# First edge stage of a graph network: four banks for the sums, one pair of banks for the edge weights, another order of the steps

## The chip, the core and the metric

The kernel runs on one NeuronCore of a Trainium2 chip. The core has TensorE (PE, matmuls), VectorE (DVE), ScalarE (ACT), GpSimd (POOL), SyncE (SP, which here only issues DMAs) and 16 DMA engines. TensorE can write only to PSUM, which has eight banks of 128 partitions x 512 fp32. The metric is the device time of one execution in microseconds (us), the median of several runs.

## The reference

A two-layer network on a graph of 3125 nodes with 256 features and 53125 edges:

```
xn = layernorm(x)
x = x + segment_sum(edge_weight * (xn @ filters)[src_of_edge], row_of_edge) + L0_mix(xn)
x = x + L0_ffn(layernorm(x))
xn = layernorm(x)
x = x + L1_gnn(xn, edge_attr_8, edge_attr_4, ...) + L1_mix(xn)
x = x + L1_ffn(layernorm(x))
```

The first sum over edges gathers one row of xn per edge, multiplies it by the edge's weight and adds it to the row of its node (the product with `filters` comes after the sum). `L1_gnn` needs, for each edge, 256 edge weights that depend on the edge's 8 attributes alone:

```
h = silu(edge_attr @ fc_w1 / sqrt(8))
h = silu(h @ fc_w2 / sqrt(64))
w = h @ fc_w3 / sqrt(64)          # four parts of 64, each later multiplied by an entry of edge_attr_4
```

## The kernel before

The kernel is a row of stages, each a block with one hand-written instruction stream for each engine, and waits on semaphores between them. The first stage sorts the edges by bucket (half a tile of nodes) into 464 tiles of 128 edges. The stage of this change, `first_edges`, does two things side by side for these tiles: the first sum over edges, and the edge weights of the second layer, which it stores in DRAM for a later stage.

**The sums, tile j.** GpSimd gathers 128 rows of 256 values (`gather_rows`, L590) into one of 16 slots of `g`; at every eighth tile it waits until the sums of the tile eight places back are done (L589). ScalarE multiplies the rows by the edge weight (`weigh`, L711). VectorE builds one-hot matrices for four tiles at a time (`one_hots`, L750). TensorE multiplies one-hot and rows (`sums`, L829, four matmul instructions) into bank 0 or 1, by turns. VectorE adds that bank to the bucket's row of `acc` in SBUF (`add`, L768); it first loads the bucket's number into a register.

**The edge weights.** Tiles come in groups of four (g_), octets of eight (o) and rounds of sixteen (i). Once a round ScalarE copies the attributes of 16 tiles (`attributes`), TensorE transposes them (`turn`, bank 5) and ScalarE copies them back (`turned`). For each octet TensorE runs `layer1` and `layer2` into banks 4 and 5 and ScalarE applies silu after each. For each group TensorE runs `weights` in two pairs (L818) into two banks: 2 and 3 for even groups, 6 and 7 for odd ones. VectorE empties each of the two banks with a multiply into `wout` (`evacuate`, L757), and SP stores the group (L671). `weights` of a group waits until the group two before it is emptied (L820).

**The order.** Each engine's stream is written out by hand for 16 tiles (VectorE, SP: `each_round`, one round in the loop body) or 32 tiles (TensorE, ScalarE: `two_rounds`). With `u` the tile in its round, `at` its place in the octet: TensorE runs `layer2` of the next octet ahead of the sums of tile 0, `weights` of the next group ahead of tiles 2 and 3, `turn` ahead of u = 3, `layer1` of the octet after next ahead of tile 5, and `weights` of the group after that ahead of tiles 6 and 7. VectorE empties a group's banks behind the adds of the second and third tile of that same group. Nothing is reordered at run time: an engine that waits holds all that stands behind it.

The sums of a tile may start when the add that last read their bank is done. The semaphore `s_acc` counts the clearing of `acc` as one, so the line

```
wait(pe, s_acc, j)
```

lets the sums of tile j start once the add of tile j-2 is done.

Of the kernel before, what the change touches and what calls it, by code (L numbers as in the profile page):

```python
# [9 lines left out]
ALU = mybir.AluOpType  # L10
# [3 lines left out]
P = 128  # L14
# [18 lines left out]
MUL = 64  # L33
# [90 lines left out]
def wait(engine, sem, value):  # L124

    if not (isinstance(value, int) and value <= 0):
        engine.wait_ge(sem, value)
# [447 lines left out]
def flat(buffer, t):  # L575

    return buffer[:, bass.ds(t, 1), :].rearrange("p o f -> p (o f)")
# [42 lines left out]
def first_edges(c, acc):  # L620
# [4 lines left out]
    with ExitStack() as ctx:  # L625
# [29 lines left out]
        s_wt = c.sem("e0_s_wt")  # L655
        s_wev = c.sem("e0_s_wev")
        s_wd = [c.sem(f"e0_s_wd{k}") for k in range(GR)]
        block = ctx.enter_context(nc.Block())
        rec = c.rec

# [22 lines left out]
        @block.scalar  # L683
        def _(act):
            def attributes(r, k):
                wait(act, s_tp, r - 1)
                nc.scalar.copy(attr[:, k % 2, :].rearrange("p (j b) -> p j b", j=UN),  # L687
                               rec[:, bass.ds(r * UN, UN), R_ATTR:R_ATTR + NB]).then_inc(s_at, 1)

            def turned(r, k):  # L690
                act.wait_ge(s_tp, r + 1)
                wait(act, s_l1, r * 2 - 2)
                nc.scalar.copy(attr_t[:, k % 2, :], bank[5][:, 0:P]).then_inc(s_att, 1)

            def layer1(o, k):
                act.wait_ge(s_l1, o + 1)
                wait(act, s_l2, o - 1)
                for e in range(2):
                    r = nc.scalar.activation(h1[:, k % 2, e * 2 * P:(e + 1) * 2 * P], bank[4 + e][:, 0:2 * P], ACT.Silu,
                                             scale=float(NB) ** -0.5)  # L700
                r.then_inc(s_h1, 1)

            def layer2(o, k):
                act.wait_ge(s_l2, o + 1)
                wait(act, s_wt, o * 2 - 2)
                for e in range(2):
                    r = nc.scalar.activation(h2[:, k % 2, e * 2 * P:(e + 1) * 2 * P], bank[4 + e][:, 2 * P:], ACT.Silu,
                                             scale=float(MUL) ** -0.5)
                r.then_inc(s_h2, 1)

            def weigh(i, j, u):  # L711
                act.wait_ge(s_got[u], i * 16 + 16)
                nc.scalar.activation(g[:, u, 0:D], g[:, u, 0:D], ACT.Copy,  # L713
                                     scale=flat(rec, j)[:, R_W:R_W + 1]).then_inc(s_weighed, 1)

            def body(parity):
                def tile(i, u, last):
                    half, at = u // OCT, u % OCT
                    o = i * 2 + half
                    left = 1 - half if last else 2  # L720
                    if not (last and u == UN - 1):
                        weigh(i + (u + 1) // UN, i * UN + u + 1, (u + 1) % UN)
                    if at == 0 and left >= 1:
                        layer2(o + 1, half + 1)
                    if u == 1 and not last:
                        attributes(i + 1, parity + 1)
                    if u == 4 and not last:
                        turned(i + 1, parity + 1)
                    if at == 6 and left >= 2:
                        layer1(o + 2, half)  # L730
                return tile

            act.wait_ge(s_rec, 16)
            attributes(0, 0)
            turned(0, 0)
            layer1(0, 0)
            layer2(0, 0)
            layer1(1, 1)
            weigh(0, 0, 0)
            act.wait_ge(s_rest, 16)  # L740
            two_rounds(act, body)

        @block.vector
        def _(dve):
            v = nc.vector
            v.memset(acc[:, :, :], 0.0).then_inc(s_acc, 1)  # L746
            dve.wait_ge(s_rec, 16)
            v.tensor_copy(c.dst_all[:, 0:SOON], rec[:, 0:SOON, R_DST]).then_inc(s_list, 1)

            def one_hots(j, u):  # L750

                v.tensor_tensor(oh[:, u % (2 * OG):u % (2 * OG) + OG, :],
                                bcast(c.iota[:, :].unsqueeze(1), [P, OG, MB]),
                                bcast(rec[:, bass.ds(j, OG), R_LOCAL:R_LOCAL + 1], [P, OG, MB]),
                                ALU.is_equal).then_inc(s_oh, 1)

            def evacuate(i, g_, k, h):  # L757

                if h == 0:
                    dve.wait_ge(s_wt, g_ + 1)  # L760
                    if not (isinstance(i, int) and i == 0):
                        dve.wait_ge(s_wd[k], i * 16)
                src = bank[(2 if k % 2 == 0 else 6) + h][:, :].rearrange("p (t b f) -> p t b f", t=2, b=2)
                by = rec[:, bass.ds(g_ * GM + h, 3), :][:, 0:3:2, R_SH:R_ONE + 1:R_ONE - R_SH]
                v.tensor_tensor(wout[:, k, h:h + 3:2, :].rearrange("p t (b f) -> p t b f", b=2), src,  # L765
                                bcast(by.unsqueeze(3), [P, 2, 2, 2 * MUL]), ALU.mult).then_inc(s_wev, 1)

            def add(i, u):  # L768
                j = i * UN + u
                b = dve.value_load(c.bucket_of[0:1, bass.ds(j, 1)], min_val=0, max_val=NK)  # L770
                dve.wait_ge(s_mm, j + 1)
                dve.wait_ge(s_acc, j + 1)
                v.tensor_tensor(flat(acc, b), flat(acc, b), bank[u % 2][:, 0:P + 1], ALU.add).then_inc(s_acc, 1)  # L773

            def tile(i, u, last):
                j, g_, k, at = i * UN + u, i * GR + u // GM, u // GM, u % GM
                if at == 0 and not (last and u == UN - OG):
                    one_hots(j + OG, u + OG)
                add(i, u)
                if at == 1:  # L780
                    evacuate(i, g_, k, 0)
                if at == 2:
                    evacuate(i, g_, k, 1)

            one_hots(0, 0)
            dve.wait_ge(s_rest, 16)
            v.tensor_copy(c.dst_all[:, SOON:], rec[:, SOON:, R_DST]).then_inc(s_list, 1)
            each_round(dve, tile)

        @block.tensor  # L790
        def _(pe):
# [25 lines left out]

            def weights(g_, k, pair):  # L818
                if pair == 0:
                    wait(pe, s_wev, g_ * 2 - 2)  # L820
                col = (k % 2 * 2 + pair) * P
                for h in range(2):
                    half = slice(h * MUL, h * MUL + MUL)
                    r = mm(bank[(2 if k % 2 == 0 else 6) + h][:, pair * 4 * MUL:(pair + 1) * 4 * MUL],  # L824
                           h2[half, k // 2 % 2, col:col + P], w3[half, :], start=True, stop=True)
                if pair == 1:
                    r.then_inc(s_wt, 1)

            def sums(i, j, u):  # L829
                pe.wait_ge(s_weighed, j + 1)  # L830
                if u % OG == 0:
                    pe.wait_ge(s_oh, i * (UN // OG) + u // OG + 1)
                wait(pe, s_acc, j)
                for side in range(2):
                    at = slice(side * MB, (side + 1) * MB)
                    r = mm(bank[u % 2][at, 0:P + 1], oh[:, u % (2 * OG), :], g[:, u, side * P:(side + 1) * P + 1],  # L836
                           start=True, stop=True)
                r.then_inc(s_mm, 1)

            def body(parity):  # L840
                def tile(i, u, last):
                    half, at, j = u // OCT, u % OCT, i * UN + u
                    o, g_ = i * 2 + half, i * GR + half * 2
                    left = 1 - half if last else 2
                    if at == 0 and left >= 1:
                        layer2(o + 1, half + 1)
                    if at in (2, 3):
                        weights(g_ + 1, half * 2 + 1, at - 2)
                    if u == 3 and not last:
                        turn(i + 1, parity + 1)  # L850
                    if at == 5 and left >= 2:
                        layer1(o + 2, half, (parity + 1, i + 1))
                    if at >= 6 and left >= 1:
                        if at == 6:
                            pe.wait_ge(s_h2, o + 2)
                        weights(g_ + 2, half * 2 + 2, at - 6)
                    sums(i, j, u)
                return tile

# [1938 lines left out]
```

## Time and profile before

| | us |
|---|---|
| median of 3 runs | 3088.22 (3078.27 to 3091.76) |
| the profiled execution | 3088.93 |
| its span, first to last instruction | 3087.2 |
| mean granted TensorE clock, share of full speed | 0.805 |

| engine | busy us | share of the span |
|---|---|---|
| TensorE (PE) | 2000.3 | 65% |
| VectorE (DVE) | 1767.9 | 57% |
| GpSimd (POOL) | 1576.0 | 51% |
| ScalarE (ACT) | 976.9 | 32% |

The stage of the change begins at about 640 us, its first gather is issued at 646.0 us, its last at 1267.4 us, and its last add is at 1286.5 us. Shares over the whole span mix stages with different limits, so what follows reads this stage alone: which engine keeps an even pace, who waits for whom, and the granted clock of TensorE, which is either full (2.4 GHz, shown as 1.00) or half (1.2 GHz, 0.50). Lines such as "[1.08 <-DVE acc L773]" in an order of time give the idle time of the engine before that instruction and the instruction that ended it; "issue" is time in which the engine waited for nothing that the profile shows.

### The profile page before, as it was taken

To read this page: it belongs to the slowest core of one execution; us is meant where nothing else is said; L and a number is where in the kernel's file an instruction comes from. 1 tells how busy PE (TensorE), PEld (TensorE's weight loads), DVE (VectorE), ACT (ScalarE), POOL (GpSimd) and SP (SyncE) were. 2 spreads that over 40 slices of the span, in tenths; PEclk is the share of its full clock that TensorE was granted. 3 is DMA by queue.
4 is the path that set the end of the run, shared out by engine and by line. 5 is a ranking of instruction groups with operands and counts; after the bars stand their busy time and mean duration, and the time that the engine had idled before them with its cause. 6 is when DMAs were issued, how large, how long until landed. Compare 5 with 4: busy or idle time off the path is not lost. (4 is left out here: it accounts for less than half of the span.)

```text
span 3087.2 us, 55760 instructions
## 1 busy us (share of the span) xinstructions
PE 2000.3 (65%) x15416; PEld 1437.8 (47%) x15416; DVE 1767.9 (57%) x3504; ACT 976.9 (32%) x3085; POOL 1576.0 (51%) x1526
## 2 busy tenths in 40 slices
PE   5340000058788888789668849995666666648997
PEld 1340000034444444467543428884666666535665
DVE  7630000035555554469459978878999998674332
ACT  1000000034444444224133420005666666312333
POOL 0877777767766666300000026626777776003554
PEclk8555555578987777789789979998999999759999
DMA  4100000046655555500011149967777777042333
GB/s 147 47 6 7 7 7 6 7 165 203 205 191 192 188 191 186 112 8 0 20 31 35 35 98 249 252 156 269 229 229 229 235 228 207 4 168 71 57 57 47
DMA packets 175335, 368.94 MB, mean 120 GB/s; under 512 B 41736, under 2 KB 104443, under 8 KB 172920
## 3 DMA queue, kind: packets, MB, share of 16 engines
q1 hardware_dynamic: 104456, 212.58, 22.3%
q0 software_dynamic: 70768, 155.01, 19.6%
q8 instruction: 54, 0.88, 0.1%
q14 instruction: 57, 0.47, 0.1%
HBM read 259.29 MB, written 108.16 MB: 119 GB/s over the span
## 5 line engine op out<-in xcount | busy, mean ns | idle before, releaser
L590 POOL DMA_INDIRECT g<-z_rows,dst_all x464 | 442.5, 954 | 187.2 <-issue 133.2
L346 POOL DMA_INDIRECT rec_sorted<-rec_in,row x416 | 425.7, 1023 | 201.0 <-issue 130.5
L2046 POOL DMA_INDIRECT e_g<-y_rows,dst_all x348 | 404.0, 1161 | 165.8 <-issue 97.2
L2058 ACT ACTIVATE e_ohs<-e_oh,rec 128x64 f32<-128x64 f32 x1392 | 345.0, 334 | 201.4 <-DVE e_oh L2073 198.3
L2135 PE MATMUL bank<-e_prod,e_oh 128*64 128x128 f32 x928 | 192.2, 291 | 192.5 <-DVE e_prod L2091 192.5
L773 DVE TENSOR_TENSOR acc<-acc,bank 128x129 f32 x464 | 134.5, 290 | 299.8 <-PE bank L836 212.8
L797 PE MATMUL bank<-ident,e_attr 128*128 128x128 f32 x29 | 11.0, 379 | 446.0 <-ACT e_attr L687 446.0
L836 PE MATMUL bank<-g,oh 128*64 128x129 f32 x1856 | 231.4, 338 | 98.2 <-DVE acc L773 75.1
L612 POOL DMA_INDIRECT far<-y_rows,dst_all x116 | 137.5, 1185 | 295.7 <-DVE mx_qt L1776 252.4
L746 DVE MEMSET acc<- 128x6579 f32 x1 | 5.5, 5541 | 438.2 <-issue 438.2
L836 PEld LDWEIGHTS bank<-g,oh 128*64 128x64 f32 x1856 | 114.8, 157 | 249.7 <-issue 130.2
L2091 DVE TENSOR_TENSOR e_prod<-e_w,e_g 128x768 f32<-128x768 f32 x232 | 220.8, 952 | 0.0
L713 ACT ACTIVATE g<-g,rec 128x256 f32<-128x256 f32 x464 | 207.1, 506 | 40.4 <-DMA g<-z_rows,dst_all 39.8
L797 PEld LDWEIGHTS bank<-ident,e_attr 128*128 128x128 f32 x29 | 4.5, 154 | 458.8 <-issue 458.8
L2100 DVE TENSOR_TENSOR acc<-acc,bank 128x256 f32 x464 | 193.3, 417 | 33.0 <-PE bank L2141 14.4
L2136 PE MATMUL bank<-e_prod,e_oh 128*64 128x128 f32 x928 | 209.6, 309 | 0.0
L824 PE MATMUL bank<-ew,e_h 64*128 64x256 f32 x928 | 198.1, 511 | 0.0
L1975 PE MATMUL bank<-mx_work,mx_bd 128*128 128x250 f32 (+1 forms) x832 | 176.0, 369 | 23.5 <-DVE mx_work L1820 23.5
L2135 PEld LDWEIGHTS bank<-e_prod,e_oh 128*64 128x64 f32 x928 | 94.8, 143 | 207.0 <-ACT e_ohs L2058 120.9
L2137 PE MATMUL bank<-e_prod,e_ohs 128*64 128x128 f32 x928 | 186.5, 284 | 0.0
L1975 PEld LDWEIGHTS bank<-mx_work,mx_bd 128*128 128x128 f32 x832 | 154.0, 191 | 42.2 <-DVE mx_work L1820 25.0
L765 DVE TENSOR_TENSOR e_wout<-bank,rec 128x512 f32<-128x512 f32 x232 | 159.5, 688 | 3.2
(431 smaller groups left out, 5087.8 us busy)
## 6 DMA issues: line engine op xcount, KB each, us to landing
w_rows<-e_wout SPq DMA_DIRECT2D x116, 512.0 KB, 3.3
e_w<-w_rows SPq DMA_DIRECT2D x116, 512.0 KB, 4.0
mx_shf<-q_rows SPq DMA_DIRECT2D x192, 125.0 KB, 6.2
e_g<-g_rows SPq DMA_DIRECT2D x29, 512.0 KB
g_rows<-far POOLq DMA_DIRECT2D x14, 1024.0 KB, 8.3
ex_w<-in_L_ffn_W SPq DMA_DIRECT2D x16, 512.0 KB, 10.3
g<-z_rows,dst_all POOLq DMA_INDIRECT x464, 3.3
rec_sorted<-rec_in,row POOLq DMA_INDIRECT x416, 2.1
```

Of the source, the lines that this page charges most:

```text
L346: nc.gpsimd.indirect_dma_start(out=c.rec_dram, out_offset=bass.IndirectOffsetOnAxis(ap=row[0:n, t:t + 1], axis=0), in_=rec_in[0:n, t, :], ...
L590: nc.gpsimd.indirect_dma_start(out=slots[j % UN], out_offset=None, in_=table, in_offset=bass.IndirectOffsetOnAxis(ap=c.dst_all[:, j:j + 1] ...
L713: nc.scalar.activation(g[:, u, 0:D], g[:, u, 0:D], ACT.Copy, scale=flat(rec, j)[:, R_W:R_W + 1]).then_inc(s_weighed, 1)
L824: r = mm(bank[(2 if k % 2 == 0 else 6) + h][:, pair * 4 * MUL:(pair + 1) * 4 * MUL], h2[half, k // 2 % 2, col:col + P], w3[half, :], start ...
L836: r = mm(bank[u % 2][at, 0:P + 1], oh[:, u % (2 * OG), :], g[:, u, side * P:(side + 1) * P + 1], start=True, stop=True)
L1975: mm(bank[i % 2][:, 0:w], bd[:, half, s, :], work[:, i % 2, s * QC:s * QC + w], start=s == 0, stop=False)
L2046: nc.gpsimd.indirect_dma_start(out=g[:, u, :], out_offset=None, in_=c.y_dram, in_offset=bass.IndirectOffsetOnAxis(ap=c.dst_all[:, j:j + 1] ...
L2058: r = nc.scalar.activation(ohs[:, u % 8, d, :], oh[:, u, :], ACT.Copy, scale=flat(rec, j)[:, R_SH + 1 + d:R_SH + 2 + d])
L2091: return v.tensor_tensor(prod[:, u % 8:u % 8 + OG, 1 + 3 * kind:4 + 3 * kind, :], bcast(w[:, u:u + OG, 1 + kind:2 + kind, :], [P, OG, 3, M ...
L2100: v.tensor_tensor(flat(acc, b), flat(acc, b), bank[u % 8][:, 0:4 * MUL], ALU.add).then_inc(s_acc, 1)
L2135: mm(low[:, 0:4:2, :], one, of[:, 0:2, :], start=True, stop=False)
L2136: mm(high[:, 0:4:2, :], one, of[:, 2:4, :], start=True, stop=False)
```

## The change

The sums go round four banks (0, 1, 6 and 7), and wait for the add of tile j-4. The edge weights of every group use banks 2 and 3, and wait until the group before is emptied. On VectorE the emptyings move one group ahead: behind the second and third add of a group the banks of the next group are emptied; those of the first group are emptied ahead of the loop. On TensorE `weights` move from tiles 2, 3, 6, 7 of an octet to tiles 0, 1, 4, 5, `layer2` from 0 to 2, `turn` from u = 3 to u = 5, `layer1` from 5 to 7; on ScalarE the activations move with them.

```
+        sums_bank = [bank[0], bank[1], bank[6], bank[7]]
...
 # ScalarE
-                    if at == 0 and left >= 1:
+                    if at == 2 and left >= 1:
                         layer2(o + 1, half + 1)
...
-                    if u == 4 and not last:
+                    if u == 5 and not last:
                         turned(i + 1, parity + 1)
-                    if at == 6 and left >= 2:
+                    if at == 7 and left >= 2:
                         layer1(o + 2, half)
...
 # VectorE
-                src = bank[(2 if k % 2 == 0 else 6) + h][:, :].rearrange("p (t b f) -> p t b f", t=2, b=2)
+                src = bank[2 + h][:, :].rearrange("p (t b f) -> p t b f", t=2, b=2)
...
-                v.tensor_tensor(flat(acc, b), flat(acc, b), bank[u % 2][:, 0:P + 1], ALU.add).then_inc(s_acc, 1)
+                v.tensor_tensor(flat(acc, b), flat(acc, b), sums_bank[u % 4][:, 0:P + 1], ALU.add).then_inc(s_acc, 1)
...
                 add(i, u)
-                if at == 1:
-                    evacuate(i, g_, k, 0)
-                if at == 2:
-                    evacuate(i, g_, k, 1)
+                if at in (1, 2) and not (last and k == GR - 1):
+                    evacuate(i + (k + 1) // GR, g_ + 1, (k + 1) % GR, at - 1)
 
             one_hots(0, 0)
+            evacuate(0, 0, 0, 0)
+            evacuate(0, 0, 0, 1)
...
 # TensorE
                 if pair == 0:
-                    wait(pe, s_wev, g_ * 2 - 2)
+                    wait(pe, s_wev, g_ * 2)
...
-                wait(pe, s_acc, j)
+                wait(pe, s_acc, j - 2)
...
-                    r = mm(bank[u % 2][at, 0:P + 1], oh[:, u % (2 * OG), :], g[:, u, side * P:(side + 1) * P + 1],
+                    r = mm(sums_bank[u % 4][at, 0:P + 1], oh[:, u % (2 * OG), :], g[:, u, side * P:(side + 1) * P + 1],
...
-                    if at == 0 and left >= 1:
+                    if at in (0, 1):
+                        weights(g_ + 1, half * 2 + 1, at)
+                    if at == 2 and left >= 1:
                         layer2(o + 1, half + 1)
-                    if at in (2, 3):
-                        weights(g_ + 1, half * 2 + 1, at - 2)
-                    if u == 3 and not last:
+                    if u == 5 and not last:
                         turn(i + 1, parity + 1)
-                    if at == 5 and left >= 2:
+                    if at in (4, 5) and left >= 1:
+                        if at == 4:
+                            pe.wait_ge(s_h2, o + 2)
+                        weights(g_ + 2, half * 2 + 2, at - 4)
+                    if at == 7 and left >= 2:
                         layer1(o + 2, half, (parity + 1, i + 1))
-                    if at >= 6 and left >= 1:
-                        if at == 6:
-                            pe.wait_ge(s_h2, o + 2)
-                        weights(g_ + 2, half * 2 + 2, at - 6)
                     sums(i, j, u)
```

## Rows read from the trace of the kernel before

**Rows 1.** Instructions of L590, 640-864 and 864-1268 us: ns min/median/max, first to last start

```profile
L590 POOL DMA_INDIRECT g<-z_rows,dst_all x172: 942/947/1195, 646.0 to 863.0; - x172
...
L590 POOL DMA_INDIRECT g<-z_rows,dst_all x292: 941/947/1077, 864.3 to 1267.4; - x146
...
  PE bank L836: 42.4, 18
```

**Rows 2.** The page's costliest groups: busy us, mean ns | idle before, releaser

```profile
L836 PE MATMUL bank<-g,oh 128*64 128x129 f32 x1856 | 231.4, 338 | 98.2 <-DVE acc L773 75.1
```

**Rows 3.** Windows: busy us (count) of PE, PEld, DVE, ACT, POOL; clock; DMA share; GB/s

```profile
780.00:864.00 84.00, 64.92 (x508) 35.30 (x507) 45.92 (x115) 40.25 (x111) 63.36 (x67) 1.00 0.63 206
864.00:1264.00 400.00, 350.31 (x2186) 189.40 (x2185) 203.73 (x509) 170.03 (x466) 275.06 (x289) 0.77 0.60 186
```

**Rows 4.** Windows of L836 alone: matmuls, weight loads, clock; four matmuls are a tile

```profile
801.69:821.89 20.20, 7.05 (x64) 3.54 (x64) 1.00 0.65 214
864.90:909.30 44.40, 16.40 (x128) 8.16 (x128) 0.77 0.59 189
```

**Rows 5.** Order of time, VectorE, one round at full clock: start, duration, idle before

```profile
801.69 0.29 DVE L773 TENSOR_TENSOR acc<-acc,bank 128x129 f32 x1 [1.09 <-issue]
...
802.67 0.29 DVE L773 TENSOR_TENSOR acc<-acc,bank 128x129 f32 x1 [0.70 <-PE bank L836]
803.00 0.69 DVE L765 TENSOR_TENSOR e_wout<-bank,rec 128x512 f32<-128x512 f32 x1
...
803.99 0.29 DVE L773 TENSOR_TENSOR acc<-acc,bank 128x129 f32 x1 [0.30 <-PE bank L836]
...
804.20 0.68 DVE L765 TENSOR_TENSOR e_wout<-bank,rec 128x512 f32<-128x512 f32 x1
...
805.18 0.29 DVE L773 TENSOR_TENSOR acc<-acc,bank 128x129 f32 x1 [0.29 <-PE bank L836]
...
806.33 0.29 DVE L773 TENSOR_TENSOR acc<-acc,bank 128x129 f32 x1 [0.53 <-PE bank L836]
...
820.01 0.29 DVE L773 TENSOR_TENSOR acc<-acc,bank 128x129 f32 x1 [0.19 <-PE bank L836]
...
821.89 0.29 DVE L773 TENSOR_TENSOR acc<-acc,bank 128x129 f32 x1 [0.85 <-issue]
```

**Rows 6.** Windows around two falls of the clock, columns as in rows 3

```profile
905.30:909.30 4.00, 2.42 (x19) 1.17 (x17) 1.85 (x6) 2.09 (x7) 3.09 (x4) 1.00 0.74 241
909.30:919.50 10.20, 10.10 (x48) 5.55 (x48) 4.53 (x12) 3.69 (x11) 5.99 (x8) 0.50 0.56 188
...
925.80:929.80 4.00, 2.67 (x22) 1.38 (x22) 1.70 (x5) 2.44 (x7) 3.02 (x4) 1.00 0.67 216
```

**Rows 7.** Order of time, TensorE at full clock: weights, sums, second layer, loop head

```profile
896.01 0.70 PE L824 MATMUL bank<-ew,e_h 64*128 64x256 f32 x4
896.64 0.44 PE L836 MATMUL bank<-g,oh 128*64 128x129 f32 x4
897.01 0.70 PE L824 MATMUL bank<-ew,e_h 64*128 64x256 f32 x4
...
902.94 1.13 PE L815 MATMUL bank<-e_h,ew 128*128 128x256 f32 x4
904.00 0.44 PE L836 MATMUL bank<-g,oh 128*64 128x129 f32 x4
...
907.10 0.44 PE L836 MATMUL bank<-g,oh 128*64 128x129 f32 x4 [1.08 <-DVE acc L773]
```

**Rows 8.** The same at half clock

```profile
911.82 1.22 PE L824 MATMUL bank<-ew,e_h 64*128 64x256 f32 x4
912.97 0.70 PE L836 MATMUL bank<-g,oh 128*64 128x129 f32 x4
...
915.38 2.07 PE L815 MATMUL bank<-e_h,ew 128*128 128x256 f32 x4
917.38 1.13 PE L836 MATMUL bank<-g,oh 128*64 128x129 f32 x8
```

More of the change, by code:

```diff
@@ L823, in weights @@
                     half = slice(h * MUL, h * MUL + MUL)
-                    r = mm(bank[(2 if k % 2 == 0 else 6) + h][:, pair * 4 * MUL:(pair + 1) * 4 * MUL],
+                    r = mm(bank[2 + h][:, pair * 4 * MUL:(pair + 1) * 4 * MUL],
                            h2[half, k // 2 % 2, col:col + P], w3[half, :], start=True, stop=True)
```

## The prediction

> **What bounds the kernel now.** I read the shares by slice first, then the stage's waits, then one round in order of time at each clock level. The change touches one stage, the first edge pass, 464 tiles between the first gather at 646.0 us and the last at 1267.4 us [rows 1]. Its wait that looks removable is TensorE standing in front of the sums for VectorE's add: 75.1 us in all [rows 2].
>
> GpSimd is the floor. From 780 to 864 us it issued 67 gathers in 84 us, 1.254 us a gather, with TensorE's clock granted at 1.00 throughout; from 864 to 1264 us it issued 289 in 400 us, 1.384 us each, at a mean clock of 0.77 [rows 3]. GpSimd's wait for TensorE lies nearly all in this second part: 42.4 us [rows 1]. At the floor 464 gathers take 464 x 1.254 = 582 us; from first to last they took 621.4 us. So 39 us is the most that can be won.
>
> VectorE stands right beside that floor. At full clock one round of 16 tiles took 20.20 us [rows 4], against 16 x 1.254 = 20.06 for GpSimd. Its adds are not long (0.29 us), but each starts 1.0 to 1.3 us after the last, because after an emptying of 0.69 the next add comes 0.30 later and after another add 0.69 later. A group of four tiles, add to add, is 806.33 - 801.69 = 4.64 us; the last add of a round to the first of the next is 1.88 where inside a round the same step (with the one-hots between) is 1.15 [rows 5]. That is a loop head of 0.73 us on VectorE. Neither the adds nor the emptyings get fewer in the change.
>
> What separates 20.20 from the later pace is TensorE's clock. From 864.9 to 909.3 us 128 sum matmuls, 32 tiles, took 44.4 us, 22.2 a round [rows 4]. In it the clock alternates between 2.4 and 1.2 GHz, about once a round: in the 84 us in which it stayed up TensorE was busy 64.92 [rows 3]; at the head of a round it was busy 2.42 of 4 us, and the clock was down for the next 10.2 us, with TensorE busy 10.10 of them; a round later it was busy 2.67 of 4 ahead of the next fall [rows 6]. So one fall costs 22.2 - 20.2 = 2.0 us of pace, and 18.25 rounds (292 gathers [rows 1]) of it make 36.5 of the 39 us.
>
> **The change part by part.** *Four sum banks.* The sums of tile j now wait for the add of j-4, not j-2. The 75.1 us of waits go. They are worth nothing by themselves where VectorE sets the pace: the idle moves to the next gate. At the head of a round the old gate showed as 1.08 us in front of the third tile's sums [rows 7].
>
> *One pair of banks for the weights.* This adds a wait. Weights of group g+1 may be written only after both emptyings of group g; before, those of g-1 sufficed, which had long been done. The second emptying now stands behind the add of the third tile of a group, and the next weights stand in TensorE's order at the head of the next group, so behind them queue that group's sums, then ScalarE's next weighing through its layer waits, then the gathers, which need the sums' count. So TensorE can be at most about one tile ahead of VectorE at each group's end, whatever the four banks allow.
>
> What TensorE waits there at 2.4 GHz follows from starts [rows 7]: weights to sums 0.63, sums to the next work 0.37, second layer to sums 1.06. A group with the second layer is 2 x (0.63 + 0.37) + 1.06 + 0.44 + 0.37 = 3.87 us against VectorE's 4.64: it stands still 0.77 us in one piece, and 0.77 + 0.73 = 1.5 us at the loop head. The old order had the same idle in more, smaller pieces. VectorE itself isn't starved: sums of the third tile end 0.15 + 2.0 + 1.06 + 0.44 = 3.65 us after the gate, and its add would start at about 4.64 - 0.21 - 0.69 = 3.74. That leaves 0.1 us, so whatever delays TensorE there is now late in full.
>
> At 1.2 GHz it is late: weights to sums 1.15, sums to weights 0.63, second layer to sums 2.00 [rows 8]. The third tile's sums end 0.15 + 2 x (1.15 + 0.63) + 2.00 + 0.70 = 6.4 after the gate; add, emptying and the way back (0.11 + 0.21 + 0.69 + 0.15) open the next gate at 7.6, while TensorE was ready at 0.15 + 6.89 = 7.0. That is 0.5 us per eight tiles, about 0.45 us per fall, 13 us over 29 rounds at most. I take it at nothing in the sum, since the rise usually comes inside that group, and keep 13 for the range.
>
> *Layers and emptyings moved.* The order of weights, second layer, weights, first layer on TensorE is the same ring, turned by two tiles, and weights come a group later in it. The second layer's weights wait for ScalarE's two activations; those end some 1 us after the layer while TensorE has two sums and the gate above, which hides them. Without that cover they would cost some 0.3 us a half round, 17 us in all. Emptyings come one group earlier on VectorE, the same count (232) and the same place behind an add; the two ahead of the loop run while VectorE has nothing to do. SP's stores of the edge weights go out a group earlier, and a slot is reused after the same four groups: nothing. The transpose of the attributes moves from tile 3 to 5: nothing, as it lies in the same idle.
>
> *The sum.* In the first 10.75 rounds (172 gathers, 646.0 to 863.0 us, 1.269 us each, 20.3 a round [rows 1]) falls cost nearly nothing. I expect the new gate, with the idle in large pieces and TensorE never more than a tile ahead, to bring the once-a-round fall from the start: 10.75 x (22.2 - 20.3) = 20 us. The other 18.25 rounds stay at 22.2: 0. Against the profiled run's own 3088.9 us (span 3087.2; the median of the runs shown is 3088.2) that is 3109 us.
>
> One rule speaks of buffers. The Trainium skill (TensorE: Matmul & The Clock Gate, HAM oscillation) says that after a matmul kernel had been rearranged against an oscillating clock, "Adding PSUM double-buffering gave no further gain". By it the four banks alone would leave the time at 3089; the trace has the oscillation (mean clock 0.77), and no run here yet shows what more banks do.
>
> **The rivals.** *Faster: the head no longer lowers the clock.* For it: the 1.08 us gate of the old order goes, and between 780 and 864 us the clock stayed up for four rounds at the floor's pace, so such a state exists. Against: the new gate puts 1.5 us near the same place, and VectorE's 20.20 leaves no room to catch up after a fall. If the later rounds all ran at 20.2 the time falls by 36.5, at best 39; half of the falls gone is 18. I put it at -36, 3053 us, with -39 to -16. It decides if fewer than half of the heads are followed by a fall.
>
> *No change.* The pieces of idle move, the clock falls as often and as late in the stage as now: 3089 us. For it: work on every engine is the same, and VectorE's pace bounds both. Against: the gate's slack of 0.1 us.
>
> *Much slower.* Every group's stop brings a fall and the clock is low nearly throughout. With the first layer taken like a pair of weights, eight tiles at 1.2 GHz then take 4 x (1.15 + 0.63) + 2.63 + 1.78 + 2 x 0.63 = 12.9 us [rows 8], 1.6 a tile. Even at 1.5 that is 464 x 1.5 = 696, +75, 3164 us; at 1.6 it is +121. Against: three of the four stops in a round are 0.8 to 1.2 us.
>
> **How the numbers follow.** The fall in every round has 45%, with its own range 3097 (half of the early rounds escape) to 3140 (13 for the low-clock gate, and a second fall in every third round, 10 x 2 = 20). Faster has 27%, no change 21%, much slower 7%. Runs of this kernel lie within about 0.5% (15 us) of each other, which is what can be told from no change. Faster by more than that: 27% and a little of the no-change case, 0.28. Slower: most of the 45% and the 7%, 0.44. Within: 0.28. The range that leaves out the much slower case and the edge of the faster one is 3054 to 3140.
>
> **What would show it.** The add-to-add step of 4.64 a group at full clock stays (right) or shrinks (then VectorE's bound is not what I read). TensorE's idle before sums falls from 75 us to nearly nothing and reappears before the weights, about 0.8 us a group and 1.5 at the head; if it doesn't, the gate isn't binding. Mean clock from 680 to 864 us near 0.77 instead of 0.8 to 1.0 would show the early falls; a mean clock over 0.9 after 864 us and GpSimd waiting less than 20 us for TensorE would show the faster rival. Starts of other stages must only shift. The forecast is wrong if the stage's first to last gather is below 621 us.

## The result, and the profile after

The changed kernel is slower: 3139.3 us (median of 4 runs, 3112.7 to 3202.0) against 3083.2 for the kernel before, a ratio of 1.0185 with a 95% interval of 1.0128 to 1.0243. A second measurement gave 3148.2 against 3068.0, 1.0250 (1.0200 to 1.0299). The forecast was 3109, slower by 0.65%. The direction was right and the size was not: three to four times as much was lost. Even the top of the forecast's range, 3140 on a kernel of 3088.9, is a ratio of only 1.0165.

The rows below are of the profiled execution of the second measurement (3148.6 us). The execution profiled with the first result was the slowest of its four (3202 us) and isn't in the ratio. The page's costliest groups of the changed kernel (busy us, mean ns | idle before, releaser):

```profile
L590 POOL DMA_INDIRECT g<-z_rows,dst_all x464 | 440.3, 949 | 260.6 <-PE bank L837 128.2
...
L774 DVE TENSOR_TENSOR acc<-acc,bank 128x129 f32 x464 | 134.5, 290 | 363.7 <-PE bank L837 310.1
...
L825 PE MATMUL bank<-ew,e_h 64*128 64x256 f32 x928 | 223.6, 570 | 118.3 <-DVE e_wout L766 118.3
...
L837 PE MATMUL bank<-g,oh 128*64 128x129 f32 x1856 | 233.4, 364 | 1.8 <-ACT g L714 1.8
```

The sums' wait for VectorE's adds, 75.1 us in [rows 2], is gone. In its place TensorE waits 118.3 us before the weights for VectorE's emptyings (`e_wout`). GpSimd now waits 128.2 us for TensorE, where it waited 46.7 us in the whole stage before. VectorE, with the same work as before, waits 310.1 us for TensorE's sums instead of 212.8.

The lines that answer to [rows 4], sum matmuls in two stretches of the changed kernel (stretch, length, matmuls, weight loads, clock, DMA share, GB/s):

```profile
824.60:916.80 92.20, 34.15 (x218) 17.97 (x220) 0.50 0.48 159
916.80:1036.30 119.50, 37.91 (x330) 19.59 (x326) 0.80 0.53 176
```

Four matmuls are a tile, so the first stretch is 54.5 tiles at 1.69 us, 27.1 us a round, wholly at 1.2 GHz; the second is 82.5 tiles at 1.45 us, 23.2 a round. Before, a round took 20.2 or 22.2.

TensorE in order of time, the answer to [rows 7] (start, duration, idle before and its releaser):

```profile
937.86 0.70 PE L825 MATMUL bank<-ew,e_h 64*128 64x256 f32 x4 [0.67 <-DVE e_wout L766]
...
940.73 0.44 PE L837 MATMUL bank<-g,oh 128*64 128x129 f32 x4
942.81 0.70 PE L825 MATMUL bank<-ew,e_h 64*128 64x256 f32 x4 [1.64 <-DVE e_wout L766]
...
945.35 2.07 PE L816 MATMUL bank<-e_h,ew 128*128 128x256 f32 x4
947.35 0.72 PE L837 MATMUL bank<-g,oh 128*64 128x129 f32 x8
948.96 0.70 PE L825 MATMUL bank<-ew,e_h 64*128 64x256 f32 x4 [0.88 <-DVE e_wout L766]
...
954.14 1.07 PE L825 MATMUL bank<-ew,e_h 64*128 64x256 f32 x4 [1.61 <-DVE e_wout L766]
```

In these rows every group has one stop, always in front of its first weights: 0.7 to 0.9 us behind a group with the second layer, 1.6 us behind one with the first layer. The second layer at 945.35 takes 2.07 us where [rows 7] has 1.13: the clock has fallen in between, right behind the 1.64 us stop.

The table sets the kernels of this study side by side, each from one profiled execution. "At 1.2 GHz" is worked out from the granted clock in stretches of 2 us between the stage's first and last gather; the falls, from 2.4 to 1.2 GHz, are counted in the same rows. Every stage begins at 1.2 GHz; that stretch is in the second column but isn't counted as a fall, and neither is one that begins in the stage's last 4 us.

| kernel | first to last gather, us | at 1.2 GHz, us | falls | longest, us |
|---|---|---|---|---|
| before | 621.4 | 229 | 23 | 10 |
| changed (second profile) | 692.7 | 397 | 43 | 92 |
| changed (first profile) | 740.6 | 622 | 15 | 229 |
| e2, two pairs, two sum banks | 590.8 | 85 | 13 | 7 |
| e3, filler at tile 4 | 621.3 | 134 | 29 | 7 |
| e8, filler at tile 0 | 638.7 | 187 | 25 | 20 |
| e7, one pair, two sum banks | 654.2 | 267 | 39 | 24 |
| e4, early emptying | 583.9 | 156 | 41 | 10 |
| e5, the same, one-hots first | 590.0 | 153 | 30 | 10 |
| e6, the same, two sum banks | 586.5 | 87 | 15 | 10 |

Between the profiles of before and after the stage grew by 71.3 us and the whole span by 59.6 (3146.8 against 3087.2); what lies outside it, other stages with it, was 11.7 shorter, of which the stage's own tail up to the last add makes 5.7 (13.4 against 19.1 us). So the loss lies in this stage.

### The profile page after: what moved, and what is told of

It is laid out like the page before. It is cut to its first block and busy times, and to the rows that moved or that the text cites. A ratio compares the mean times of both kernels' runs of the same rounds, so it can differ in the third digit from the quotient of the medians.

```text
span 3200.2 us, 55680 instructions
## 1 busy us (share of the span) xinstructions
PE 2131.7 (67%) x15416; PEld 1509.1 (47%) x15416; DVE 1767.0 (55%) x3504; ACT 975.4 (30%) x3085; POOL 1570.3 (49%) x1526
## 5 line engine op out<-in xcount | busy, mean ns | idle before, releaser
L590 POOL DMA_INDIRECT g<-z_rows,dst_all x464 | 439.2, 947 | 309.6 <-PE bank L837 176.9
L825 PE MATMUL bank<-ew,e_h 64*128 64x256 f32 x928 | 259.1, 652 | 76.0 <-DVE e_wout L766 76.0
L837 PE MATMUL bank<-g,oh 128*64 128x129 f32 x1856 | 269.3, 410 | 8.7 <-ACT g L714 8.7
L837 PEld LDWEIGHTS bank<-g,oh 128*64 128x64 f32 x1856 | 139.6, 194 | 192.0 <-issue 117.9
L714 ACT ACTIVATE g<-g,rec 128x256 f32<-128x256 f32 x464 | 205.2, 506 | 22.2 <-DMA g<-z_rows,dst_all 21.9
L1976 PE MATMUL bank<-mx_work,mx_bd 128*128 128x250 f32 (+1 forms) x832 | 178.6, 373 | 23.3 <-DVE mx_work L1821 23.2
L825 PEld LDWEIGHTS bank<-ew,e_h 64*128 64x128 f32 x928 | 107.3, 282 | 150.5 <-DVE e_wout L766 111.7
```

Of the source, the lines that this page charges most:

```text
L590: nc.gpsimd.indirect_dma_start(out=slots[j % UN], out_offset=None, in_=table, in_offset=bass.IndirectOffsetOnAxis(ap=c.dst_all[:, j:j + 1] ...
L714: nc.scalar.activation(g[:, u, 0:D], g[:, u, 0:D], ACT.Copy, scale=flat(rec, j)[:, R_W:R_W + 1]).then_inc(s_weighed, 1)
L825: r = mm(bank[2 + h][:, pair * 4 * MUL:(pair + 1) * 4 * MUL], h2[half, k // 2 % 2, col:col + P], w3[half, :], start=True, stop=True)
L837: r = mm(sums_bank[u % 4][at, 0:P + 1], oh[:, u % (2 * OG), :], g[:, u, side * P:(side + 1) * P + 1], start=True, stop=True)
L1976: mm(bank[i % 2][:, 0:w], bd[:, half, s, :], work[:, i % 2, s * QC:s * QC + w], start=s == 0, stop=False)
```

## The experiments

The wait in front of a group's weights is called the gate. Theory A is that the one pair of banks, with the wait for the second emptying, makes TensorE stop at this gate, and that the stops cost the clock. Rivals: B, the new order of the steps; C, an unlucky execution; D, sums that run four tiles ahead.

**e1, the changed kernel once more.**

> The changed kernel unaltered, to see how often the long stretches at 1.2 GHz come. Theory A (the gate: one pair of weight banks makes TensorE stand still about 0.67 us before the weights of every octet at 1.2 GHz, and a clock that has fallen then stays down for tens to hundreds of us): every execution has such stretches, the ratio stays at 1.01 to 1.03, rounds in them take about 27 us. Theory C (chance: the clock of that one profiled execution was unlucky): ratio within 0.5% of 1, and falls last about 10 us as before.

Measured: 1.0250 (1.0200 to 1.0299), all six executions from 3119 to 3164 us; the one profiled has stretches of 92, 38, 31 and 24 us at 1.2 GHz. C falls.

**e2, the new order with the old banks.**

```
-        sums_bank = [bank[0], bank[1], bank[6], bank[7]]
+        sums_bank = [bank[0], bank[1], bank[0], bank[1]]
-                    wait(pe, s_wev, g_ * 2)
+                    wait(pe, s_wev, g_ * 2 - 2)
-                wait(pe, s_acc, j - 2)
+                wait(pe, s_acc, j)
   (weights and emptyings on banks 2, 3 for even groups and 6, 7 for odd ones, as before)
```

> New order on all engines, but the old banks: two pairs for the weights (wait for the emptying of the group two before) and two sum banks (wait for the add two before). Theory A: the stop before the weights at 1.2 GHz is gone, falls last about 10 us again, GpSimd waits under 60 us for TensorE, time within 15 us of the kernel before. Theory B (the order of layers, weights and emptyings costs it, whatever the banks): it stays 30 to 70 us slower, with TensorE standing still before the weights or the sums of tile 4 at 1.2 GHz.

Measured: 3051.2 us, 0.9950 (0.9928 to 0.9972). The page of this kernel:

```profile
L837 PE MATMUL bank<-g,oh 128*64 128x129 f32 x1856 | 216.4, 312 | 120.9 <-DVE acc L774 84.4
...
L825 PE MATMUL bank<-ew,e_h 64*128 64x256 f32 x928 | 178.8, 466 | 3.0 <-DVE e_wout L766 2.1
```

With two pairs the wait before the weights is 2.1 us in all, and the wait before the sums is back at 84.4. TensorE waits nearly as long as in the changed kernel (120.9 against 118.3 us), but in smaller pieces (between 700 and 1230 us the longest wait for an add is 0.7 us), and it was at 1.2 GHz for 85 us, not 397. A's own figures were a little off: the kernel is 17 us faster than the one before, not within 15, and the falls lasted 3 to 7 us, not 10. B falls: the new order by itself is even 0.5% faster than the old one. The bank allocation alone separates this kernel from the changed one, by 1.0250 / 0.9950, 3%.

**e7, one pair and two sum banks,** the other half of the exchange.

```
-        sums_bank = [bank[0], bank[1], bank[6], bank[7]]
+        sums_bank = [bank[0], bank[1], bank[0], bank[1]]
-                wait(pe, s_acc, j - 2)
+                wait(pe, s_acc, j)
```

> The changed kernel with two sum banks (wait for the add two before) in place of four: one pair of banks for the weights and the new order stay. Theory A (the gate before the weights costs the time): as slow as the changed kernel or slower, ratio 1.015 to 1.045. Theory D (the sums running four ahead, in banks 6 and 7, are what bunches TensorE's work and costs the clock): faster than the changed kernel by 30 us or more, ratio 0.995 to 1.01.

Measured: 1.0142 (1.0086 to 1.0198). That is just under what A gives (from 1.015) and above what D gives (up to 1.01), so D is not borne out. Against e2 only the number of weight banks differs, so with two sum banks the pair taken away costs about 2%. The sums' four banks bring nothing to the changed kernel; that they cost something (1.0142 against 1.0185 and 1.0250) isn't told apart clearly.

**e3 and e8, a filler in front of a gate.** One matmul more per octet, whose result the sums overwrite, at tile 4 (e3, shown here) or at tile 0 (e8, the same two lines there):

```
                         if at == 4:
+                            wait(pe, s_acc, j - 2)
+                            mm(sums_bank[u % 4][:, 0:160], c.ident[:, :], w3[:, 0:160], start=True, stop=True)
                             pe.wait_ge(s_h2, o + 2)
```

> The changed kernel with one matmul more (128x160, result overwritten by the sums) ahead of the gate of tile 4 of each octet, 58 in all, about 0.35 us at 2.4 and 0.64 us at 1.2 GHz. Theory A: it fills the stop, TensorE is busy throughout at 1.2 GHz, the clock comes back after about 10 us and the time falls by 20 to 60 us against the changed kernel, to 3075 to 3110, though it does more work. If the stop doesn't matter for the clock: no faster than the changed kernel, at most 20 us slower.

> The changed kernel with the same extra matmul (128x160, overwritten by the sums) ahead of the other gate, at tile 0 of each octet instead of tile 4. At 1.2 GHz that gate keeps TensorE only about 0.2 us, less than the filler's 0.64 us, and the stop of about 0.67 us at tile 4 stays. Theory A in its sharper form (it is the 0.67 us stop at tile 4 that keeps the clock down once it has fallen): no recovery, ratio 1.015 to 1.05, stretches of tens of us at 1.2 GHz as in the changed kernel. Rival (any filler helps, by keeping TensorE busier at 2.4 GHz so that the clock falls less often): ratio 1.0 to 1.012, as with the filler at tile 4.

Measured: e3 3087.7 us, 1.0071 (1.0048 to 1.0094); e8 3102.5 us, 1.0072 (1.0038 to 1.0105). More work on TensorE made the changed kernel faster in either place, by 1.8% against the second measurement and 1.1% against the first. TensorE's wait before the weights stayed as it was (123.5 and 121.2 us against 118.3); its time at 1.2 GHz fell from 397 to 134 and 187 us. So the time was lost to the clock, not to the work or to the waiting itself. The sharper form of A, that it is the stop at tile 4 at 1.2 GHz alone, falls with e8, and the rival there is borne out in so far as the clock fell less often, 29 and 25 times instead of 43. What is left of it is in the table: with the filler at tile 4 no stretch at 1.2 GHz was longer than 7 us, with the filler at tile 0 three were 14 to 20 us. Behind the second layer TensorE stopped at 1.2 GHz 29 times in the changed kernel and 13 times with the filler at tile 0, mostly for 0.67 us; with the filler at tile 4 no stop there below full clock was longer than 0.15 us.

How the pace hangs on the clock shows best with the gate held the same. The same 540 us, 700 to 1240, in the four kernels with the late gate (columns as in [rows 3]; POOL's count is the gathers). The changed kernel:

```profile
700.00:1240.00 540.00, 451.42 (x2666) 245.85 (x2666) 247.62 (x618) 208.03 (x574) 336.11 (x356) 0.70 0.52 172
```

e7, two sum banks:

```profile
700.00:1240.00 540.00, 436.19 (x2815) 238.85 (x2815) 262.44 (x655) 219.53 (x606) 356.78 (x377) 0.79 0.55 182
```

e8, filler at tile 0:

```profile
700.00:1240.00 540.00, 436.97 (x3014) 244.98 (x3014) 270.32 (x675) 227.59 (x628) 367.12 (x387) 0.85 0.58 187
```

e3, filler at tile 4:

```profile
700.00:1240.00 540.00, 432.51 (x3093) 243.58 (x3092) 278.13 (x693) 233.18 (x642) 377.99 (x400) 0.89 0.59 193
```

And the kernel before, without that gate:

```profile
700.00:1240.00 540.00, 461.72 (x3004) 249.91 (x3004) 278.37 (x694) 235.25 (x647) 381.31 (x400) 0.82 0.60 194
```

Gathers go up with the mean clock: 356, 377, 387, 400 at 0.70, 0.79, 0.85, 0.89. A us at half clock counts only half in the mean, so from 0.70 to 0.89 is 2 x 0.19 x 540 = 205 us less at 1.2 GHz, and 44 gathers more, worth 44 x 1.254 = 55 us: 0.27 us for each us at the low level, with this gate. Added to the 586 us of the stage at full clock (582, and 4 for VectorE's pace) this price gives 658 and 636 us for the stages of e7 and e8, from which it wasn't taken; they took 654.2 and 638.7. The kernel before gets 400 gathers at 0.82, so the gate has a price at a given clock too.

**e4, the gate opened a tile earlier.** One pair of banks and four sum banks stay; both pairs of weights go ahead of the first tile of a group, and the emptyings behind the first and second add, not the second and third.

```
-                if at in (1, 2) and not (last and k == GR - 1):
-                    evacuate(i + (k + 1) // GR, g_ + 1, (k + 1) % GR, at - 1)
+                if at in (0, 1) and not (last and k == GR - 1):
+                    evacuate(i + (k + 1) // GR, g_ + 1, (k + 1) % GR, at)
+                if at == 2 and not (last and k == GR - 1):
+                    one_hots(...)                 # moved from in front of the first add
-                    if at in (0, 1):
-                        weights(g_ + 1, half * 2 + 1, at)
+                    if at == 0:
+                        for pair in range(2):
+                            weights(g_ + 1, half * 2 + 1, pair)
   (the same at tile 4)
```

> The changed kernel with both pairs of weights ahead of the first tile of a group, the two emptyings behind the adds of its first and second tile (one tile earlier) and the one-hots behind the third. One pair of banks and four sum banks stay. Theory A: the gate opens a tile earlier, TensorE never stops there at 1.2 GHz, the clock comes back in 10 us; with sums up to four tiles ahead the stage is at GpSimd's pace for longer: 3045 to 3085. Theory B: as slow as the changed kernel, since the order of the layers is the same.

Measured: 3046.3 us, 0.9934 (0.9910 to 0.9958), eight executions within 10 us. It beats both kernels, and its stage, 583.9 us, is at the 582 us of GpSimd's pace in the prediction. Its gathers (line, ns min/median/max, first to last) and what GpSimd waited for:

```profile
L590 POOL DMA_INDIRECT g<-z_rows,dst_all x464: 940/946/1178, 643.1 to 1227.0; - x155
its engine sat idle before it (us, times) until:
  issue: 137.1, 450
...
  PE bank L837: 5.8, 13
```

TensorE in order of time in this kernel:

```profile
902.07 1.13 PE L825 MATMUL bank<-ew,e_h 64*128 64x256 f32 x8 [1.65 <-DVE e_wout L766]
...
907.11 1.13 PE L825 MATMUL bank<-ew,e_h 64*128 64x256 f32 x8
...
912.09 1.14 PE L825 MATMUL bank<-ew,e_h 64*128 64x256 f32 x8 [2.03 <-DVE e_wout L766]
...
917.31 1.13 PE L825 MATMUL bank<-ew,e_h 64*128 64x256 f32 x8 [0.25 <-DVE e_wout L766]
```

This was not as I expected. The stop behind the first layer is still there, 1.65 to 2.03 us, TensorE waits even longer before the weights than in the changed kernel (131.0 us in all), and the clock falls nearly as often, 41 times. But 40 of these falls lasted under 4 us, and behind a second layer that runs at 1.2 GHz, as in these rows, the stop is 0 to 0.25 us (at full clock it is 1.5 us, the median of 36). So neither the waiting nor the number of falls costs by itself; the length of the falls does. The gathers keep their lead over a short fall: GpSimd waited 5.8 us for TensorE in the whole stage.

**e5 and e6, the parts of e4.** e5 leaves the one-hots in front of the first add; e6 has two sum banks.

> As the kernel with early emptying (both pairs of weights ahead of the first tile of a group, emptyings behind its first and second add), but with the one-hots left in front of the first add, as in the changed kernel. Theory A (the place of the second emptying sets the gate, nothing else): within 10 us of the kernel with early emptying, ratio 0.990 to 0.997 to the kernel before. If the moved one-hots were what helped (a shorter issue path on VectorE): slower than it by 20 us or more, ratio over 1.0.

> The kernel with early emptying, but with two sum banks (wait for the add two before) in place of four. If the four banks are what brings it to GpSimd's pace once the gate opens early: 10 to 40 us slower than with four, ratio 0.998 to 1.008, with TensorE waiting over 50 us for the adds. If they give nothing (theory A alone): ratio 0.990 to 0.997 as with four.

Measured: e5 0.9921 (0.9875 to 0.9967), e6 0.9900 (0.9862 to 0.9939). Neither is told apart from e4. In e6 the wait for the adds came back as the rival there had it, but not the time that it put on it. The place of the emptyings does it, with the second pair of weights that moved along with it in all three; the one-hots and the four sum banks add nothing that can be measured. In e6 the stop before the weights is gone altogether and the adds hold TensorE instead:

```profile
L837 PE MATMUL bank<-g,oh 128*64 128x129 f32 x1856 | 214.3, 314 | 134.1 <-DVE acc L774 101.5
```

Between 700 and 1230 us the longest of these waits is 1.2 us, and the kernel was at 1.2 GHz for 87 us against 156 in e4, at the same pace. The Trainium skill (TensorE: Matmul & The Clock Gate, HAM oscillation) reports of one kernel that double-buffering PSUM after the loop had been rearranged brought no further gain; e4 against e6 agrees, 0.9934 and 0.9900 with four and two sum banks.

## Why the prediction was off, point by point

**Right.** GpSimd's 1.254 us a gather is the floor: e4 reached 583.9 us against 582. The four banks take the sums' wait away (75.1 to 1.8 us) and by themselves are worth nothing, as e6 and e7 show. The new wait sits where it was put, before the weights, and holds sums and gathers behind it. The mean clock from 680 to 864 us was 0.73, where 0.77 had been named as the sign of early falls. At 1.2 GHz it was reckoned at 7.6 - 7.0 = 0.6 us behind the second layer; in the 92 us at 1.2 GHz of the second profile it is 0.67:

```profile
868.39 2.07 PE L816 MATMUL bank<-e_h,ew 128*128 128x256 f32 x4
870.39 1.13 PE L837 MATMUL bank<-g,oh 128*64 128x129 f32 x8
872.19 1.23 PE L825 MATMUL bank<-ew,e_h 64*128 64x256 f32 x4 [0.67 <-DVE e_wout L766]
```

**Wrong, the first mis-sized term: the falls, "once a round".** The stop was worked out only for a group with the second layer (0.77 us), with 1.5 us once a round at VectorE's loop head. The group with the first layer was never worked out, and it has the long stop, twice a round. In the second profile the stops at full clock are 1.63 us at the head (median of 23), 1.46 us in the middle of the round, where another group with the first layer ends (22), and 0.88 us behind the second layer (24). Of the 43 falls 21 came in or within 2 us behind a stop at the head, 21 at one in the middle, and 1 at one behind the second layer. So there were 43 falls where 29 were in the sum.

In the changed kernel's rows TensorE is done with its sums at 940.73 + 0.44 = 941.2 and may go on at 942.8. Its first layer is short (0.71 us against 1.13 [rows 7]), while VectorE needs longer there: its step between the first two adds of that group was 1.38 us (939.15 to 940.53), not the 0.98 of the group in [rows 5]. Ahead of the second of these adds VectorE's load of the bucket's number into its register took 0.69 us, where most take 0.30. The kernel before had the same step, and the prediction's working could have shown it: four groups of 4.64 and a loop head of 0.73 are 19.3 us, not the 20.20 of the round. The add after the 806.33 of [rows 5] is

```profile
807.67 0.29 DVE L773 TENSOR_TENSOR acc<-acc,bank 128x129 f32 x1 [1.05 <-PE bank L836]
```

that is, 1.34 us later, although the profile puts the wait down to TensorE: there too the load took 0.65 us.

**Wrong, the second: what a fall costs.** The 2.0 us came from the kernel before, whose falls mostly lasted 10.2 us, TensorE being busy for 10.10 of them [rows 6]. The low-clock gate was priced at 0 to 13 us and taken "at nothing in the sum, since the rise usually comes inside that group". It doesn't always: in the 92 us stretch TensorE was busy 86.2 of 92.2 us and the clock stayed down (columns as in [rows 3]):

```profile
824.60:916.80 92.20, 86.24 (x409) 46.00 (x409) 37.30 (x94) 30.94 (x85) 51.72 (x55) 0.50 0.48 159
```

In such a stretch a round is 27.1 us, not 22.2. By the forecast's count there were to be 29 x 10.2 = 296 us at 1.2 GHz; there were 397, and 622 in the slowest execution. At 0.27 us each (e1 against e3) the 101 us more are 27 us. The rest of the gap between 644 us (582 + 29 x 2.0 + the 4 of VectorE's pace; the forecast's own stage was 641) and 692.7 is the higher price of the first 296: 296 x (0.27 - 0.20) = 21 us.

**Wrong, the cap.** The later 18.25 rounds were put down as unchanged, staying at 22.2 us. They too went to 23.2 and 27.1.

**The rivals.** The much slower one, every stop bringing a fall and the clock low for long, had 7% and is nearest to what happened, in parts of the stage. The faster one describes e4 to e6, which are another change.

**Not settled.** Why some falls of the changed kernel ended within 4 us and others lasted 24 to 229 us in the same code isn't shown. In the second profile TensorE did not stand still at all in 21 of the 22 falls that ended within 4 us, and did in all of the 21 longer ones. But that alone doesn't decide it, since in the kernel before TensorE was busy throughout in 9 of the 19 falls of 10.2 us. The executions of this kernel spread from 3113 to 3202 us; those of e4 from 3040 to 3050.

## What to carry to other kernels

Work a new gate out for every kind of group in the loop, at both clock levels, and not for one: the group left out had the longest stop. Check that the parts of a working add up to the whole that was measured: the missing 0.9 us a round came with the overlooked step. Ask of a freed wait where the idle goes, but don't price it by its sum: about 120 us of waiting went with a kernel 3% slower when it lay in stops before the weights (e1) than when it lay in small waits for the adds (e2), and 131 us of still longer stops cost nothing in e4, where the falls were short. A buffer given up is paid for by the step that empties it: moving the emptying one tile earlier was worth 3% here, and the two extra sum banks nothing.

## What the runs showed of the hardware

At 1.2 GHz the clock came back after 10.2 us in a fall in which TensorE was busy for 10.10 of them, and stayed down for 92 us in one in which it was busy for 86.2. An extra matmul at the gate, once in eight tiles, made a kernel 1.8% faster. Frequent falls need not cost anything: e4 had 41 of them and ran at GpSimd's pace. And a load of one number into a VectorE register ahead of an add took 0.30 us in 365 of 464 tiles of the second profile and mostly 0.5 to 1.1 us in the others; why isn't shown. The Trainium skill (TensorE: Matmul & The Clock Gate, A second HAM failure mode: psum-queue depth-cycling) tells of short idle times between groups of matmuls that make the clock swing between its levels and lower the throughput; the changed kernel agrees, with 43 falls and stops of up to 2.0 us, and e4 adds the case in which the swing is there and the throughput isn't lower.
